# A lag for every slot of a software pipeline over eight batches

## The edit

Each slot of the list gets a lag of its own, the number of steps by which its batch stands behind the newest; they run from 0 to 4, so there are 12 steps. The turn of h2, the gate, the logits and X0 to X5 have lag 3, X6 and X7 lag 4. Scores and values are each cut into two slots with other slots between. The regrouped value buffer of the cell (vals), x1 and y get a second buffer, the copy of x1 goes, and the decay and cell buffers shrink to one pair of heads. The turned rows go to bank w2 instead of w0. The load of the next vals stands at the head of a step of the DMA queue, the product for the state (kw) is made a step ahead, the weight splitting on ScalarE and the bias splitting on VectorE stand ahead of the steps, and the zeroing of the regrouped keys goes from GpSimd to VectorE, in two parts.

```diff
-SLOTS = ["A_cell", "B_scores", "M_state", "M_exp0", "B_max", "X0", "A_x1", "B_shift", "M_qk0", "X1", "B_split", "A_rms",
-         "B_values", "A_norm", "M_exp1", "X2", "A_turn", "X3", "M_qk1", "X4", "A_down", "B_o", "A_q", "X5",
-         "A_kv", "B_turn_o", "M_out0", "B_wo", "X6", "M_out1", "X7", "B_rms", "B_turn_h2", "B_gate",
-         "B_logits"]
+SLOTS = [("A_cell", 1), ("X6", 4), ("sc_a", 2), ("X7", 4), ("sc_b", 2), ("A_x1", 1), ("h2T", 3), ("M_state", 0),
+         ("scT", 2), ("M_exp0", 0), ("A_rms", 1), ("gate", 3), ("shift", 2), ("M_qk0", 0), ("logits", 3), ("A_norm", 1),
+         ("split", 2), ("A_y", 1), ("val_a", 2), ("X0", 3), ("A_turn", 1), ("val_b", 2), ("A_down", 1), ("A_q", 1),
+         ("M_out0", 0), ("A_kv", 1), ("X1", 3), ("M_exp1", 0), ("X2", 3), ("M_qk1", 0), ("X3", 3), ("turn_o", 2),
+         ("M_out1", 0), ("wo", 2), ("X4", 3), ("X5", 3), ("rms", 2)]
+LAST_LAG = max(lag for _, lag in SLOTS)
...
-            for s in range(B + 3):
-                run(s, s < B, 1 <= s <= B, 2 <= s <= B + 1, 3 <= s)
+            for s in range(B + LAST_LAG):
+                for slot, lag in SLOTS:
+                    if 0 <= s - lag < B:
+                        run(slot, s - lag, s)
...
-        vals = sb("vals", [P, NJ, NH, VW])
+        vals = [sb(f"vals{i}", [P, NJ, NH, VW]) for i in range(2)]
...
-        decay = sb("decay", [P, HH, 512])
-        cell = sb("cell", [P, HH, 512])
+        decay = sb("decay", [P, NPAIR, 512])
+        cell = sb("cell", [P, NPAIR, 512])
...
# DMA queue
+            def loads(s):
+
+                if s + 1 < B:
+                    wait(sp, pv_done, 2 * s)
+                    load_v(s + 1)
...
-                if m and s + 1 < B:
-                    sp.wait_ge(mb_ready, HH * (s + 1))
-                    load_max(s + 1)
-                    sp.wait_ge(pv_done, 2 * (s + 1))
-                    load_v(s + 1)
...
+            def run(slot, b, s):
+                if slot == "X7":
+                    sp.wait_ge(mix_acc, NX * EC * (b + 1))
+                    sp.dma_start(tok(out[b]), acc[:, :, :]).then_inc(stored, 16)
+                if slot == "M_state":
+                    loads(b)
+                if slot == "val_b":
+                    regroup_o(b)
+                if slot == "A_kv":
+                    regroup_qkv(b)
+                if slot == "M_qk1" and b + 1 < B:
+                    sp.wait_ge(mb_ready, HH * (b + 1))
+                    load_max(b + 1)
...
# GpSimd
+                if slot == "A_x1" or (slot == "M_state" and b == 0):
+                    k = b + 1 if slot == "A_x1" else 0
...
-                    if slot == "A_norm" and at(s, 1):
-
-                        pool.wait_ge(bload, 16 * 6)
-                        pool.memset(kv_all[:, :].bitcast(mybir.dt.uint32), 0).then_inc(grp_zeroed, 1)
...
# ScalarE
-                    if at(s, 0) and slot == "M_out1":
-                        split_weights()
...
+            split_weights()
+
+            def run(slot, b, s):
...
# VectorE
+            dve.memset(kv_zero[:, 0:x0 // 2], 0).then_inc(grp_zeroed, 1)
...
+            split_biases()
+            dve.wait_ge(rows_turned, 1)
...
+                    if b == 0:
+                        dve.memset(kv_zero[:, x0 // 2:], 0).then_inc(grp_zeroed, 1)
...
# TensorE
+                if slot == "sc_a":
+                    pe.wait_ge(grp_loaded, 16 * NKV * (b + 1))
+                    wait(pe, oT_lo, b)
+                    pe.wait_ge(q_lo, b + 1)
+                    scores(b, range(NG // 2))
+                if slot == "sc_b":
+                    scores(b, range(NG // 2, NG)).then_inc(sc_done, 1)
...
+                if slot == "val_a":
+                    pe.wait_ge(e_hi, b + 1)
+                    pe.wait_ge(e_lo, b + 1)
+                    wait(pe, lg_ready, done(s - 3))
...
+                    weighted(b, range(NG // 2))
+                if slot == "val_b":
+                    weighted(b, range(NG // 2, NG)).then_inc(values, 1)
...
+                if slot == "h2T":
+                    pe.wait_ge(h2_ready, b + 1)
+                    wait(pe, kv_lo, NJ * done(s - 2))
+                    wait(pe, o_ready, done(s - 3))
```

More of the change, by code:

```diff
@@ L229, in build @@
         we_raw = work[:, 0:NC * E * D].rearrange("p (c e n) -> p c e n", c=NC, e=E)
-        x1, y, hn, x2, base, h2, acc, hcell, xf = (
+        x1_even, y_even, hn, x2, base, h2, acc, hcell, xf = (
             part(k).rearrange("p (j d) -> p j d", j=NJ) for k in range(9))
@@ L234, in build @@
         o_nat = part(13).rearrange("p (j d) -> p j d", j=NJ)
-        x1_old = wo_raw
+        x1 = [x1_even, wo_raw]
+        y = [y_even, sb("y_odd", [P, NJ, D])]
         kv_all = sb("kv_all", [P, NG * T8 * 4 * H], F16)
@@ L274, in build @@
         mload = sem("mload")
-        vload = sem("vload")
+        vload = [sem(f"vload{i}") for i in range(2)]
         xload = sem("xload")
@@ L302, in build @@
         en_ready, hm_read = sem("en_ready"), sem("hm_read")
-        a_chain, b_chain = sem("a_chain"), sem("b_chain")
+        a_chain, b_chain, l_chain = sem("a_chain"), sem("b_chain"), sem("l_chain")
         a_pool, b_pool = sem("a_pool"), sem("b_pool")
-        x1_kept = sem("x1_kept")
         stat1, rs_a, stat2, rs_b = sem("stat1"), sem("rs_a"), sem("stat2"), sem("rs_b")
@@ L323, in build, with steps, done @@
         mix_done, mix_acc = sem("mix_done"), sem("mix_acc")
-        def steps(eng, run):
-            for s in range(B + 3):
-                run(s, s < B, 1 <= s <= B, 2 <= s <= B + 1, 3 <= s)
+        def steps(run):
+            for s in range(B + LAST_LAG):
+                for slot, lag in SLOTS:
+                    if 0 <= s - lag < B:
+                        run(slot, s - lag, s)
+        def done(b):
+            return min(max(b + 1, 0), B)
         def apart(eng):
@@ L355, in build @@
         W_LOADS = 16 * 14
-        A_CHAIN, B_CHAIN, AB_POOL = 7, 7, 3
+        A_CHAIN, B_CHAIN, L_CHAIN, AB_POOL = 7, 3, 4, 3
         bank_x = [bank_x0, bank_x1]
@@ L369, in build @@
         hm_v = hm[:, :, :, :].rearrange("p j (c k) e -> p j c k e", c=NC)
-        vals_v = vals[:, :, :, :].rearrange("p j (c k) e -> p j c k e", c=NC)
+        vals_v = [v[:, :, :, :].rearrange("p j (c k) e -> p j c k e", c=NC) for v in vals]
         kw_v = kw[:, :, :].rearrange("p (c k) e -> p c (k e)", c=NC)
@@ L389, in load_v @@
                 for j in range(NJ):
-                    sp.dma_start(vals[:, j, :, 0:DH],
+                    sp.dma_start(vals[b % 2][:, j, :, 0:DH],
                                  ctx_in[b, j * P:(j + 1) * P, :]
-                                 .rearrange("p (h e) -> p h e", e=DH)).then_inc(vload, 16)
+                                 .rearrange("p (h e) -> p h e", e=DH)).then_inc(vload[b % 2], 16)
             sp.wait_ge(zeroed, 1)
@@ L441, in _ @@
                                  Wo.rearrange("(h d) n -> d h n", d=HD)[c * rows + r]).then_inc(woload, 16)
-            def run(s, m, a, b, x_on):
-                f, g, e = s - 1, s - 2, s - 3
-                if m:
+            def loads(s):
+                if s + 1 < B:
+                    wait(sp, pv_done, 2 * s)
+                    load_v(s + 1)
+                if s < B:
                     wait(sp, stat2, s)
-                    sp.dma_start(xf[:, :, :], tok(x[s]))\
-                      .then_inc(xload, 16)
-                if at(s, 0):
+                    sp.dma_start(xf[:, :, :], tok(x[s])).then_inc(xload, 16)
+                if s == 0:
                     sp.wait_ge(bias_ready, 1)
@@ L454, in run @@
                                      bias_part[:, k, H:3 * H]).then_inc(bload, 16)
[L455 to L487, removed]
-                if m and s + 1 < B:
-                    sp.wait_ge(mb_ready, HH * (s + 1))
-                    load_max(s + 1)
-                    sp.wait_ge(pv_done, 2 * (s + 1))
-                    load_v(s + 1)
+            def regroup_o(b):
+                sp.wait_ge(o_ready, b + 1)
+                apart(sp)
+                wait(sp, o_loaded, 32 * b)
+                sp.dma_start(o_dst, o_grp[:, :].rearrange("p (i c) -> p i c", c=H)).then_inc(o_stored, 16)
+                sp.wait_ge(sum_ready, b + 1)
+                sp.dma_start(sum_dst, sum_grp[:, :].rearrange("p (i c) -> p i c", c=H)).then_inc(o_stored, 16)
+                sp.wait_ge(o_stored, 32 * (b + 1))
+                wait(sp, oT, b)
+                sp.dma_start(o_nat[:, :, :], tok(o_dram)).then_inc(o_loaded, 16)
+                sp.dma_start(sum_nat[:, :, :], tok(sum_dram)).then_inc(o_loaded, 16)
@@ new lines, in regroup_qkv @@
+            def regroup_qkv(b):
+                if b == 0:
+                    sp.wait_ge(grp_zeroed, 2)
+                sp.wait_ge(q_lo, b + 1)
+                apart(sp)
+                wait(sp, grp_loaded, 16 * NKV * b)
+                sp.dma_start(tok(q_dram), q_nat[:, :, :, :].rearrange("p j r c -> p j (r c)"))\
+                  .then_inc(qkv_stored, 16)
```

(211 more changed lines are left out.)

751 lines of the change are left out of this document (316 added, 435 removed).

## The computation

```python
# x, ctx: 8 batches x 256 tokens x 256; lengths are not used
x = x + tanh(g_xattn) * mlstm(layernorm(x), ctx, ctx)      # gated causal cell, 8 heads of 32
x = x + tanh(g_ffn) * ffn(layernorm(x))

def mlstm(q, k, v):                       # "M" slots, "A_cell", "A_x1"
    log_D = cumsum-of-forget-gates difference + input gate, causal
    D = exp(log_D - max(log_D))           # "M_exp"
    C = (q @ k.T / sqrt(32)) * D          # "M_qk"
    h = (C / normalizer) @ v              # "M_out"
    return layernorm(h) * ln_scale

def ffn(x):
    h = rmsnorm(x) * gamma1
    q = h @ Wq + bq                       # "A_q"
    kv = (h @ Wdown + bdown) @ Wup + bup  # "A_down", "A_kv"
    # attention across the 16 heads of each single token
    att = softmax(q_t @ k_t.T / 4)        # "scores", "max", "shift"
    x = x + (att @ v_t) @ Wo + bo         # "values", "turn_o", "wo"
    h2 = rmsnorm(x) * gamma2              # "rms", "h2 turn"
    gate = softmax(h2 @ Wg + bg)          # "gate", "logits"
    return x + sum_e gate[e] * (h2 @ We[e])   # 8 experts, "X0" to "X7"
```

## The kernel as it stood

| what | before |
|---|---|
| median time | 544.11 us |
| profiled execution | 543.53 us, span 541.8 us |
| mean granted TensorE clock | 0.754 of full speed |
| TensorE matmuls | 414.4 us busy, 76% |
| VectorE | 255.9 us busy, 47% |
| ScalarE | 125.5 us busy, 23% |
| GpSimd | 131.8 us busy, 24% |
| chain that ended last | TensorE 65%, GpSimd 8%, VectorE 7%, issue 6%, DMA 5%, ScalarE 5% |
| one steady step, from one h2 low half (286.07 us) to the next (337.34 us) | 51.3 us |

### Profiler output for the unedited kernel

How to read it: one execution, slowest core, us unless ns; L and a number is a source line. 1 busy time by engine, 2 the same in 40 slices (tenths; PEclk the granted TensorE clock), 3 DMA queues, 4 the chain that set the end, 5 groups by cost and what they waited for, 6 DMA issues and landing times.

```text
span 541.8 us, 8651 instructions
## 1 busy us (share of the span) xinstructions
PE 414.4 (76%) x3336; PEld 319.1 (59%) x3336; DVE 255.9 (47%) x595; ACT 125.5 (23%) x255; POOL 131.8 (24%) x209
## 2 busy tenths in 40 slices
PE   1792174457599599969978996999599959878777
PEld 0451154245477477747766775777478847667555
DVE  1562520571335264536644573466365635642445
ACT  1235112012132222222222222222222221221010
POOL 8325101641310520152023104110511042040000
PEclk9997555557558577967895799579867977877779
DMA  5743101005522902550382219122903270390200
GB/s 184 230 111 49 26 19 22 20 1 96 43 41 80 81 21 41 97 62 22 53 100 46 40 42 119 22 41 79 100 1 63 71 67 1 62 116 3 41 21 19
DMA packets 142671, 31.88 MB, mean 59 GB/s; under 512 B 124440, under 2 KB 140440, under 8 KB 142632
## 3 DMA queue, kind: packets, MB, share of 16 engines
q1 hardware_dynamic: 140088, 29.11, 33.2%
q10 hardware_dynamic: 2544, 2.23, 1.3%
HBM read 20.38 MB, written 10.81 MB: 58 GB/s over the span
## 4 chain that ended last, share of the span: by engine, by line
PE 65%; POOL 8%; DVE 7%; issue 6%; DMA 5%; ACT 5%; SPq 3%; POOLq 0%; DVEq 0%; ACTq 0%
PE w L1107 6%; PE bank_x L1107 6%; PE bank_x L1108 6%; PE bank_x L1109 5%; PE w L1109 5%; PE w L1108 5%; PE bank_o L1258 5%; PE bank_m L1242 3%; PE w L1151 2%; PE w L1114 2%; PE w L1289 1%; PE bank_o L1261 1%; SPq L482 1%; DVE work L976 1%; PE bank_m L1227 1%
## 5 line engine op out<-in xcount | busy, mean ns | idle before, releaser
L1094 DVE SCALAR_TENSOR_TENSOR work<-bank_x,gate,work 128x256 f32<-128x256 f32 x128 | 61.7, 482 | 62.0 <-PE bank_x L1109 59.5
L1107 PE MATMUL bank_x<-we_hi,h_hi 128*128 128x512 f32 x128 | 66.8, 522 | 0.0
L1108 PE MATMUL bank_x<-we_lo,h_hi 128*128 128x512 f32 x128 | 59.6, 465 | 0.0
L1109 PE MATMUL bank_x<-we_hi,h_lo 128*128 128x512 f32 x128 | 58.4, 457 | 0.0
L635 POOL TENSOR_TENSOR off<-off,wg_b 128x264 f32<-128x264 f32 x8 | 5.0, 629 | 168.5 <-ACT off L789 168.5
L1258 PEld LDWEIGHTS bank_o<-vals,cell 128*128 128x128 f32 x256 | 34.9, 216 | 2.7 <-issue 2.2
L1258 PE MATMUL bank_o<-vals,cell 128*128 128x33 f32 x256 | 35.0, 296 | 1.5 <-ACT off L789 1.5
L1107 PEld LDWEIGHTS bank_x<-we_hi,h_hi 128*128 128x128 f32 x128 | 30.6, 239 | 9.2 <-issue 1.4
L1109 PEld LDWEIGHTS bank_x<-we_hi,h_lo 128*128 128x128 f32 x128 | 29.6, 231 | 7.8
L1108 PEld LDWEIGHTS bank_x<-we_lo,h_hi 128*128 128x128 f32 x128 | 30.3, 237 | 4.6
L1107 PE MATMUL w<-q_grp,kv_all 128*128 128x16 f16 x256 | 26.5, 182 | 7.4 <-issue 7.3
(11 more groups left out here) (244 smaller groups left out, 965.1 us busy)
## 6 DMA issues: line engine op xcount, KB each, us to landing
kv_dram<-kv_nat SPq DMA_DIRECT2D x8, 512.0 KB, 2.8
kv_all<-kv_dram SPq DMA_DIRECT2D x64, 64.0 KB, 3.9
kv_all<-in_x SPq DMA_DIRECT2D x2, 1024.0 KB, 11.7
cell<-in_ctx SPq DMA_DIRECT2D x8, 256.0 KB, 5.5
work<-in_L_ffn_We ACTq DMA_DIRECT2D x2, 1024.0 KB, 16.3
vals<-in_ctx SPq DMA_DIRECT2D x16, 128.0 KB, 2.9
work<-in_x SPq DMA_DIRECT2D x8, 256.0 KB, 2.6
q_dram<-q_nat SPq DMA_DIRECT2D x8, 256.0 KB, 2.1
```

The costliest lines, as they stand in the source:

```text
L1094: dve.scalar_tensor_tensor(out=acc[:, j, :], in0=bank_x[k % 2][:, u * D:(u + 1) * D], scalar=gate[:, j, ex:ex + 1], in1=(base if ex == 0 e ...
L1107: pe.matmul(dst, a_hi, b_hi, start=start, stop=False, skip_group_check=True)
L1108: pe.matmul(dst, a_hi, b_lo, start=False, stop=False, skip_group_check=True)
L1109: return pe.matmul(dst, a_lo, b_hi, start=False, stop=stop, skip_group_check=True)
```

## A guess before measuring

The prediction took TensorE to set the end, in steps of 51.3 us. It summed 5.9 + 4.5 - 3 = 7.4 us a step, 52 over seven steps, and 10 in the fill: 544 - 52 - 10 = 482 us, range 452 to 512.

## Measured

Slower: a run takes 3.0% more time than it did.

The changed kernel takes 562.43 us, the median of four runs (559.51 to 567.98), against 544.56 us before: a ratio of 1.0305 with a 95% interval of 1.0234 to 1.0376. It is 3% slower. Executions of the changed kernel and of its variants spread by one to three per cent with the granted clock; the ratios leave the disturbed ones out.

A forecast was written before the change was run, and what follows sets the result against it.

The forecast's parts named there:

- The edge waits would be covered: TensorE's step-edge waits for normalised h2 and its low half, with the logits about 5.9 us a step, should be covered.
- New short waits would cost 3 us a step: Shorter distances before the values (low probabilities, logits) and behind the turned rows add an estimated 3 us of waits a step.
- Half-clock stretches would shrink: Slow TensorE stretches behind the step's edge and the value products, costing up to 9 us a step, should give back 4.5.
- A half-clock stretch costs half its length: TensorE's 12 and 6 us stretches at 0.50 were priced at (12 + 6) / 2 = 9 us a step.
- Cutting scores and values in halves would help the clock: Breaking up the score and value blocks, behind which TensorE's clock fell, should shrink slow stretches; part of the 4.5 us.
- The fill would give 10 us: In the fill, the 11.6 us kw wait goes and about 8.6 us of weight splitting moves earlier; 10 us net.
- The sum: Net over the steady steps: 5.9 + 4.5 - 3 = 7.4 us a step less, over seven steps 52 us.
- The way to a slower time that the prediction named: Short new waits halve the clock in half the 18 us stretch: about 577 us; chance of slower by over 1% 0.04.

## Review

### Why the prediction was wrong

The main cause of the slower time is one division on VectorE. The kernel before divides the attention output by its sums four slots ahead of the slot that turns (transposes) the output; the change merged the division into that slot, so that VectorE reaches it only behind the accumulation of the expert product X3, and TensorE, whose next work is that turn, waits 2.1 us in every steady step at full clock; then it runs the cell output and the output projection that follow partly at half clock. With that division alone put ahead of the second cell product, the changed kernel took 536.65 instead of 562.43 us; with it alone put late in the kernel before, that one took 580.51 instead of 544.01 us. Both directions of the same move, minus 25.8 and plus 36.5 us, carry the sign of the result.

The idle time itself explains only about half of either. In the first pair the wait shrank by 12.1 us over the execution (18.3 to 6.2), in the second it grew by 18.0 (2.5 to 20.5). The rest came with the clock: behind the turn it stood between 0.50 and 0.57 in five steps out of five of the changed kernel and at 1.00 in five out of five with the division early. The Trainium skill, "TensorE: Matmul & The Clock Gate", section "A second HAM failure mode: psum-queue depth-cycling", describes a kernel in which frequent short idle spells between groups of matmuls make the clock go back and forth; the trace agrees in so far as a short wait, of 2.1 or 2.6 us once a step, stands before each such fall.

Point by point:

- **The edge waits would be covered, 5.9 us a step.** Right: 23.5 and 15.2 us over the execution became 1.9 and 1.8.
- **New short waits would cost 3 us a step.** Wrong by more than half, and the step that failed first: 6.7 us a step were measured, the mean of five steps: 2.95 ahead of the turned scores, 2.1 ahead of the turned output, 1.4 ahead of the values and 0.3 ahead of the down projection. The prediction saw only the shorter distances to the values and behind the turned rows (1.4 and 0.3). The two large ones are VectorE's order: the division behind an accumulation, and the low half of h2 behind another batch's residual, whose 3 us of VectorE work stand between. The Trainium skill, "TensorE: Matmul & The Clock Gate", section "Architectural detail: the array is 16× 32×32, not 1× 128×128", says that VectorE and ScalarE take their queue strictly in order; the timeline agrees, with the division at 335.00 us directly behind the accumulation begun at 334.08.
- **Half-clock stretches would shrink, 4.5 us a step, once the edge wait is covered and the score and value blocks are cut.** Wrong in sign: the granted clock over five steps went from 0.80 to 0.78, and the products of a step took 3.5 us longer (55.2 less 6.7 of waits, against 51.0 less 6.0), most of it in the projections and in the turns, shift and key and value products.
- **A half-clock stretch costs half its length.** Wrong as a price for every product. The 16-column products of scores and values do not feel the clock: in the kernel before, these two-microsecond stretches hold 66 of them at 0.50 and 65 at 1.00:

```profile
290.00:292.00 2.00, 2.00 (x66) 2.00 (x64) 1.51 (x9) 0.22 (x1) 0.18 (x1) 0.50 0.04 8
...
304.00:306.00 2.00, 2.00 (x65) 2.00 (x64) 1.84 (x6) 0.06 (x1) 1.09 (x3) 1.00 0.22 38
```

  An expert product of six wide matmuls took 2.92 us at half clock (308.10 to 311.02) and 1.40 at full clock (327.12 to 328.52). Before the change the half-clock stretch at the edge lay over the scores too, where it cost nothing; the change moved the scores to full clock, in all five steps, and left wide products at half clock. Half the length is a fair price for those alone: the products other than scores and values had 6.5 us more of a step at half clock (14.4 to 20.9), and the products in all took 3.5 us longer.
- **Cutting scores and values in halves would help the clock.** Right for the full steps and without worth in the whole. With the division early and the residual behind the low half of h2, five full steps took 242.8 us at a clock of 0.86 with the halves apart, and 254.8 us at 0.75 with them rejoined, in one execution each; the fill and the last steps took 9.2 us of that back, and the medians were 533.72 and 535.63 us.
- **The fill would give 10 us.** The mechanism was half right, the size off: 6.3 us by the first score maximum. The earlier weight splitting gave 8.6 at the end of the first cell. The wait for kw stayed at 13.1 us in all against 13.4, now in four spells.
- **The sum.** Predicted a step 7.4 us shorter; measured, 6.0 of waits removed, 6.7 added and 3.5 lost in the products make it 4.2 us a step longer, the mean of five steps.
- **The way to a slower time that the prediction named** (short new waits pull the clock down in half of the full-clock stretch, 9 us more a step beside 3 of waits: 577 us, chance 0.04). This is the mechanism that came true, with both terms mis-sized: 3.5 us more in the products instead of 9, and 6.7 of waits instead of 3. That 577 is near 562.43 is in part luck, as the two errors go opposite ways.

The gain that was forecast was partly there to be had: with the division early, the residual behind the low half of h2, X0 ahead of the values and the turn of h2 ahead of the second score half, the same pipeline took 514.07 us, 6% below the kernel before. Left open is how the clock answers each wait: moving the division returned about twice the wait it removed, while the last two moves, in the one execution of each kernel that was profiled, shortened the time by 13.5 us and the waits by 13.2.

### What to carry to other kernels

When slots are reordered for TensorE, walk each other engine's queue in the new order and ask, for every result that TensorE needs next, what stands ahead of it there; work merged into the slot that uses it is the first suspect. Price a new wait in the middle of a full-clock stretch above its length, and a half-clock stretch by the wide products that lie in it, not by its length. Then take the waits of one step in the new trace and cover each: here four such moves made minus 6% out of plus 3%.

### What was not expected of the hardware

A wait of 2.1 to 2.6 us once a step cost 25.8 to 36.5 us over an execution, 2.0 to 2.1 times its own sum (12.1 and 18.0 us), as the clock fell to 0.50 behind it. And the matmuls of 16 columns ran as fast at either clock, 66 and 65 in two microseconds, so that a half-clock stretch over the scores cost nothing.
